# Attention outputs moved by whole groups and pairs of groups, stack reloads in three transfers

## What was changed

The outputs of a group are copied into one tile of 1024 columns, with one such tile for even and one for odd groups, and are stored to memory as they are, in one transfer. For a pair, the denominators, the numerators, the store of the inverses and their spreading over 128 rows are one transfer each. The delays of the schedule are others. The last pair's denominators are read from memory 16 times over, straight into `a_den`, and inverted there, the last 512 columns in four pieces of 128. Stack reloads after the first two groups read rows 0 to 111 in one transfer (the spare rows 48 to 63 are filled with ones in memory), q one more of 2 rows. Loads of x and stores of results take two tiles at a time, with three buffers of two tiles for four of one. In the diff, "..." stands for lines left out; removed functions are in full above.

```diff
@@ -83,12 +85,12 @@
             for r, part in enumerate(order):
                 rows = src[first:first + PAIR * HD, part, SEQ * bt:SEQ * (bt + 1)].rearrange("(c d) n -> d c n", d=HD)
                 sp.dma_start(to[n, SIDE * side + r * HD:SIDE * side + (r + 1) * HD, :, :], rows).then_inc(laid, 16)
-    for side in range(2):
-        to = scratch["sk"][n, SIDE * side + STACK:SIDE * side + ROWS, :, :].rearrange("a c (t q) -> a (c t) q", q=P)
-        sp.dma_start(to, ones[:].broadcast_to([PARTS, PAIR * QT, P])).then_inc(laid, 16)
-
-
-LAYING = 2 * 2 * 3 + 2
+    for name, first, rows in (("sk", STACK, SPARE), ("sq", STACK, SPARE), ("sk", SIDE + STACK, PARTS)):
+        to = scratch[name][n, first:first + rows, :, :].rearrange("a c (t q) -> a (c t) q", q=P)
+        sp.dma_start(to, ones[0:rows].broadcast_to([rows, PAIR * QT, P])).then_inc(laid, 16)
+LAYING = 2 * 2 * 3 + 3
 def load_stacks(sp, scratch, to_q, to_k, n, loaded):
@@ -97,6 +99,18 @@
         for side in range(2):
             rows = slice(SIDE * side, SIDE * side + ROWS)
             sp.dma_start(to[rows, :, :].bitcast(F32), src[n, rows, :, :]).then_inc(loaded, 16)
+def reload_k(sp, scratch, to_k, n, loaded):
+    rows = slice(0, SIDE + STACK)
+    sp.dma_start(to_k[rows, :, :].bitcast(F32), scratch["sk"][n, rows, :, :]).then_inc(loaded, 16)
+def reload_q(sp, scratch, to_q, n, loaded):
+    for rows in (slice(0, SIDE + STACK), slice(SIDE + STACK, SIDE + ROWS)):
+        sp.dma_start(to_q[rows, :, :].bitcast(F32), scratch["sq"][n, rows, :, :]).then_inc(loaded, 16)
 def stack_views(tensors):
@@ -149,6 +163,11 @@
         if m >= 2:
             sp.wait_ge(s.done, s.at[m - 2, NP - 1] + 1)
+        if m >= AHEAD:
+            rows = slice(0, SIDE + STACK)
+            sp.dma_start(s.q[m % 2][rows, :, :].bitcast(F32), s.scratch["sq"][m, rows, :, :]).then_inc(s.loaded[m % 2], 16)
+            sp.dma_start(s.k[m % 2][rows, :, :].bitcast(F32), s.scratch["sk"][m, rows, :, :]).then_inc(s.loaded[m % 2], 16)
+            return
         for side in range(2):
             rows = slice(SIDE * side, SIDE * side + STACK)
             sp.dma_start(s.of_side(m, side)[rows, :, :].bitcast(F32), s.scratch["sq"][m, rows, :, :]).then_inc(s.loaded[m % 2], 16)
@@ -786,33 +805,43 @@
 GATE_AT = 2 * NS
-DELAYS = {"move": 1, "gather": 5, "invert": 9, "keep": 10, "spread": 14, "divide": 20, "high": 20, "low": 22}
-NEAR_DELAYS = {"move": 1, "gather": 4, "invert": 7, "keep": 8, "spread": 11, "divide": 15, "high": 15, "low": 17}
-LAST_DELAYS = {"move": 1, "gather": 2, "invert": 3, "keep": 3, "spread": 4, "divide": 5, "high": 5, "low": 6}
-
-
-def part_copied_at(n, half):
+PAIR_DELAYS = {"gather": 4, "invert": 8, "keep": 9, "spread": 11,
+               ("divide", 0): 15, ("high", 0): 15, ("low", 0): 17, ("divide", 1): 18, ("high", 1): 18, ("low", 1): 20}
+NEAR_DELAYS = {"gather": 3, "invert": 5, "keep": 6, "spread": 7,
+               ("divide", 0): 10, ("high", 0): 10, ("low", 0): 11, ("divide", 1): 11, ("high", 1): 11, ("low", 1): 13}
+def copied_at(n, half):
     return NS * n + LAST_STEP[half] + LATE
-def part_schedule():
+def output_schedule():
     stages, tiles = {}, {}
-    for n in range(N_GROUPS):
-        last = n == N_GROUPS - 1
...
+    for n in range(N_GROUPS - 1):
+        at = copied_at(n, 1)
+        stages.setdefault(at + 1, []).append((n, "store"))
+        if n % 2:
+            for stage, delay in (NEAR_DELAYS if n == N_GROUPS - 3 else PAIR_DELAYS).items():
+                stages.setdefault(at + delay, []).append((n, stage))
+        if n % HG == HG - 1:
+            for half in range(2):
                 for j in range(TILES):
-                    tiles.setdefault(at + (7 + j if last else 24 + 3 * half + 2 * j), []).append(QT * (n // HG) + TILES * half + j)
...
-        oout = [b.sb(f"a_oout{half}", [P, BANK]) for half in range(2)]
-        num = [[b.sb(f"a_num{u}{half}", [P, BANK]) for half in range(2)] for u in range(2)]
-        flat = [b.sb(f"a_flat{half}", [P, FLAT]) for half in range(2)]
-        den = [b.sb(f"a_den{half}", [P, BANK]) for half in range(2)]
+        oout = [b.sb(f"a_oout{u}", [P, SEQ]) for u in range(2)]
+        num = [b.sb(f"a_num{u}", [P, SEQ]) for u in range(2)]
+        flat, den = b.sb("a_flat", [P, FLAT]), b.sb("a_den", [P, SEQ])
...
-            def move(n, half):
-                sp.wait_ge(o_copied, 2 * n + half + 1)
...
+            def rows_of(n, first, columns):
+                heads = scratch["o"][n - 1:n + 1, :, columns].rearrange("g (j r) n -> (g j) r n", r=2 * HD)
+                return heads[:, first:first + HD, :]
+            def store_outputs(n, columns):
+                sp.dma_start(scratch["o"][n, :, columns], oout[n % 2][:, columns]).then_inc(o_stored[n % 2], 16)
+            def gather(n):
+                pair = n // 2
+                for u in range(2):
+                    sp.wait_ge(o_stored[u], 16 * (pair + 1))
+                if pair:
+                    sp.wait_ge(inv_stored, 16 * pair)
+                sp.dma_start(flat[:], rows_of(n, HD, slice(0, SEQ))[:, 0, :].rearrange("h (c t) -> h c t", t=FLAT)).then_inc(flat_loaded, 16)
+                if pair >= 2:
+                    sp.wait_ge(normed, 2 * (pair - 1))
+                sp.dma_start(num[pair % 2][:], rows_of(n, 0, slice(0, SEQ))).then_inc(num_loaded, 16)
+            def keep_inverse(n):
+                sp.wait_ge(inverted, n // 2 + 1)
+                sp.dma_start(scratch["inv"][n // 2].rearrange("h (c t) -> (h c) t", t=FLAT), flat[:]).then_inc(inv_stored, 16)
+            def spread(n):
+                pair = n // 2
+                sp.wait_ge(inv_stored, 16 * (pair + 1))
+                if pair:
+                    sp.wait_ge(divided, 2 * pair)
+                else:
+                    sp.wait_ge(gated, 1)
+                sp.dma_start(den[:], scratch["inv"][pair].rearrange("h (o n) -> h o n", o=1).broadcast_to([2 * HG, HD, SEQ])).then_inc(inv_loaded, 16)
+            def load_last(half):
+                columns = slice(BANK * half, BANK * (half + 1))
+                sp.wait_ge(o_stored[0], 16 * (N_GROUPS // 2))
+                sp.wait_ge(o_stored[1], 16 * (N_GROUPS // 2 + half))
+                if half == 0:
+                    sp.wait_ge(normed, NORMED)
+                sp.dma_start(den[:, columns], rows_of(N_GROUPS - 1, HD, columns)).then_inc(last_loaded[half], 16)
+                sp.dma_start(num[1][:, columns], rows_of(N_GROUPS - 1, 0, columns)).then_inc(last_loaded[half], 16)
+            def load_x(p):
+                c = p % PAIR_BUFS
+                if p >= PAIR_BUFS:
+                    sp.wait_ge(added, 2 * (p - PAIR_BUFS) + 2)
+                sp.dma_start(xt[c][:], x[2 * P * p:2 * P * (p + 1), :].rearrange("(t p) d -> p t d", p=P)).then_inc(x_loaded[c], 16)
+            def store(p):
+                c = p % PAIR_BUFS
+                sp.wait_ge(added, 2 * p + 2)
+                sp.dma_start(out[2 * P * p:2 * P * (p + 1), :].rearrange("(t p) d -> p t d", p=P), res[c][:]).then_inc(stored[c], 16)
             sp.dma_start(wo_raw[:], wout.rearrange("(c p) n -> p c n", p=P)).then_inc(wo_loaded, 16)
-            for i in range(TILE_BUFS):
-                load_x(i)
+            for p in range(PAIR_BUFS):
...
-                if step in (1, FOURS + 1, NS - 2) and searched:
+                if step in (FOURS, NS - 2) and searched:
                     search.load(sp, searched.pop(0))
-                if step == 0:
-                    if n and n + 1 < N_GROUPS:
+                if step in (0, 1) and n and n + 1 < N_GROUPS:
+                    loaded = keep["qk_loaded"][(n + 1) % 2]
+                    if step == 0:
                         sp.wait_ge(st_done, NU * n)
+                        reload_k(sp, scratch, ks[(n + 1) % 2], n + 1, loaded)
+                    else:
                         sp.wait_ge(search.stored, STORES * (n + 2))
-                        load_stacks(sp, scratch, qs[(n + 1) % 2], ks[(n + 1) % 2], n + 1, keep["qk_loaded"][(n + 1) % 2])
+                        reload_q(sp, scratch, qs[(n + 1) % 2], n + 1, loaded)
...
+            act.wait_ge(proj_done, N_TILES - QT)
+            for c in range(TILES):
+                act.wait_ge(divided, NORMED + c + 2)
+                nc.scalar.activation(onh[1][:, 1, P * c:P * (c + 1)], num[1][:, BANK + P * c:BANK + P * (c + 1)], ACT.Copy).then_inc(chunk_high, 1)
         @block.vector
         def _(dve):
             def copy_o(n, half):
                 dve.wait_ge(av_done, NS * n + LAST_STEP[half] + 1)
-                if n:
-                    dve.wait_ge(moved[half], 16 * HG * n)
...
+                if n >= 2:
+                    dve.wait_ge(o_stored[n % 2], 16 * (n // 2))
+                nc.vector.tensor_copy(oout[n % 2][:, BANK * half:BANK * (half + 1)], o_ps[half][:]).then_inc(o_copied, 1)
+            def invert(n):
+                dve.wait_ge(flat_loaded, 16 * (n // 2 + 1))
+                nc.vector.reciprocal(flat[:], flat[:]).then_inc(inverted, 1)
```

(174 more changed lines are left out.)

2 lines of the change are left out of this document (1 added, 1 removed).

## What the kernel has to compute

```python
def reference(x, w_qkv, w_out, W1, B1, W2, B2, LN_G, LN_B):
    xn = layernorm(x)
    # attention: 16 heads of 16 features, causal, softmax over keys
    q, k, v = split(xn @ w_qkv)
    scores = where(causal, q @ k.T / sqrt(16), NEG)
    s = (softmax(scores) @ v) @ w_out
    # feed-forward: 6 blocks, 256 -> 1024 -> 256, residual, layernorm between
    y = xn
    for i in range(6):
        y = gelu(y @ W1[i].T + B1[i]) @ W2[i].T + B2[i] + y
        if i < 5:
            y = layernorm(y) * LN_G[i] + LN_B[i]
    return x + s * silu(y)
```

## The kernel as it stood

| what | value |
|---|---|
| time, median of 3 runs | 1749.15 us (1745.37 to 1750.45) |
| the profiled execution's own time | 1748.1 us |
| its span in the profile | 1746.4 us |
| granted TensorE clock, mean | 0.969 |
| attention stage | from 1344 us to the end, 403 us |
| in that stage: DMA | 49.44 MB, mean 123 GB/s, 50.6% of 16 engines |
| transfers of outputs there (`a_num<-a_oout`, `denominators<-a_oout`) | 128 and 128, of 32 KB and 2 KB |
| `a_flat<-denominators`, `inverses<-a_flat` | 16 and 16, of 16 KB |
| `a_den<-inverses` | 128, of 32 KB; 8 issues take 3.6 us of SyncE's queue |
| stack reloads there | 56, of 400 KB, four to a group |
| VectorE reciprocal, 128x32 | 348 ns |

### One profiled run, no edit

The page is one execution under the profiler, slowest core; times in us unless marked ns, Lnnn a source line. Parts: engine busy times, 40 slices in busy tenths (PEclk is TensorE's granted clock), DMA queues, the critical chain, the costliest instruction groups (busy, mean ns, idle before and its releaser), DMA issues. The chain is left out here.

```text
span 1746.4 us, 29192 instructions
## 1 busy us (share of the span) xinstructions
PE 1642.2 (94%) x11024; PEld 1326.3 (76%) x11024; DVE 1152.9 (66%) x2884; ACT 855.7 (49%) x1163; POOL 317.2 (18%) x306
## 2 busy tenths in 40 slices
PE   6989999999999999999999999999998988898993
PEld 5879988888889888898888888889896433344442
DVE  7736777777777777777776777675554765465622
ACT  3444444444444444444443444344444976586871
POOL 1021111111111111111111111111102223223342
PEclk9989999999999999999999999999998998898996
DMA  8858334334021020020200200221103556664433
GB/s 278 306 180 210 88 87 92 85 87 87 7 46 26 7 49 14 16 50 13 49 8 22 49 8 13 37 77 22 41 1 79 123 135 127 136 172 122 133 86 91
DMA packets 81037, 142.20 MB, mean 81 GB/s; under 512 B 19200, under 2 KB 54272, under 8 KB 74112
## 3 DMA queue, kind: packets, MB, share of 16 engines
q1 hardware_dynamic: 80896, 140.33, 31.8%
HBM read 109.34 MB, written 51.90 MB: 92 GB/s over the span
## 5 line engine op out<-in xcount | busy, mean ns | idle before, releaser
L626 ACT ACTIVATE m_hid<-m_h_ps,m_b1s 128x512 f32<-128x512 f32 x384 | 264.7, 689 | 696.9 <-PE m_h_ps L729 676.8
L692 DVE TENSOR_TENSOR m_hidl<-m_hid,m_hidh 128x512 fp32r<-128x512 f32 x384 | 282.7, 736 | 271.3 <-ACT m_hidh L629 270.2
L981 ACT ACTIVATE a_prob<-a_st_ps 128x1024 f32<-128x1024 f32 x288 | 278.9, 1023 | 90.0 <-PE a_st_ps L1060 86.4
L742 PE MATMUL m_y_ps<-shared,m_hidh 128*128 128x256 f32 x1536 | 283.7, 283 | 0.0
L729 PE MATMUL m_h_ps<-m_xth,shared 128*128 128x512 f32 x768 | 275.6, 400 | 6.3 <-issue 3.9
L593 POOL TENSOR_TENSOR xres<-xres,m_b2s 128x1024 f32<-128x1024 f32 x48 | 132.8, 2767 | 745.0 <-DVE xres L645 745.0
L629 ACT ACTIVATE m_hidh<-m_h_ps,m_b1s 128x512 fp32r<-128x512 f32 x384 | 260.7, 679 | 0.0
L742 PEld LDWEIGHTS m_y_ps<-shared,m_hidh 128*128 128x128 f32 x1536 | 247.4, 189 | 14.6
L742 PE MATMUL m_y_ps<-w2h,m_hidh 128*128 128x256 f32 x768 | 217.0, 283 | 0.0
L742 PE MATMUL m_y_ps<-shared,m_hidl 128*128 128x256 f32 x768 | 215.6, 281 | 0.0
L742 PE MATMUL m_y_ps<-w2l,m_hidh 128*128 128x256 f32 x768 | 214.3, 279 | 0.0
(11 more groups left out here) (112 smaller groups left out, 2658.5 us busy)
## 6 DMA issues: line engine op xcount, KB each, us to landing
shared<-q_stacks SPq DMA_DIRECT2D x32, 400.0 KB
shared<-k_stacks SPq DMA_DIRECT2D x32, 400.0 KB
q_stacks<-q_parts SPq DMA_DIRECT2D x96, 128.0 KB
k_stacks<-k_parts SPq DMA_DIRECT2D x96, 128.0 KB
mk<-k_stacks SPq DMA_DIRECT2D x32, 384.0 KB, 10.5
mq<-q_stacks SPq DMA_DIRECT2D x22, 384.0 KB, 5.1
q_parts<-mq SPq DMA_DIRECT2D x16, 512.0 KB, 4.3
k_parts<-mk SPq DMA_DIRECT2D x16, 512.0 KB, 3.8
```

Of the source, the lines that this page charges most:

```text
L626: nc.scalar.activation(hid[n % 2][:], h_ps[n % 2][:], ACT.Gelu, bias=b1s[i % 2][:, k:k + 1])
L692: nc.vector.tensor_tensor(hidl[n % 4][:], hid[n % 2][:], hidh[n % 4][:].bitcast(F32), ALU.subtract).then_inc(low_done, 1)
L742: m = nc.tensor.matmul(y_ps[:, j, :], h[n % 4][:, j * P:(j + 1) * P], w[par][:, k, :], start=(k == 0 and j % 2 == 0 and h is hidh and w is ...
L981: nc.scalar.activation(to, scores, ACT.Exp).then_inc(exp_done, 1)
```

## A guess before measuring

The prediction took VectorE's 63.3 us of waits for inverses and denominators to stall the attention stage, otherwise paced by exponentials and matmuls. It summed 1749 - 34 (waits) - 4 (tail) = 1711 us, range 1690 to 1737 us.

## Timing with the edit

The kernel now needs 2.3% less time.

The changed kernel takes 1707.99 us (1706.21 to 1708.58, 4 runs) against 1748.5 us (1745.37 to 1750.45, 4 runs) for the kernel before: a ratio of 0.9768, 95% interval 0.9751 to 0.9785, or 40.5 us less. The profiled execution has a span of 1706.1 us.

The account below looks back on a forecast made before the run.

Parts of the forecast that it names:

- The sum: Whole kernel: 1749 - 34 - 4 = 1711 us, with 34 us won from VectorE's waits and 4 us net after the last steps.
- What bounds the stage: Attention stage: stalls begin at VectorE's waits for spread inverses and gathered denominators; maxima, output copies and TensorE's next matmuls stand behind.
- The size of that term: VectorE's waits in the attention stage: 63.3 us less 25 gives 38 us, of which 34 us counted as gain.
- The step that failed: SyncE's queue, attention stage: issues fall to 6 for a pair, waits for gathers and inverses halve; part of the 34 us.
- the stacks grow by an eighth: Stack reloads: about 12 MB added on 49 MB, at a DMA share of half, counted among the added bytes.
- Fewer issues: SyncE's queue: 52 issues for a pair, some 24 us in order, become 6, about 3 us.
- The second output tile: Output copies: the buffer, free before only when the previous group's moves landed, gets a whole group more; no separate size.
- Waiting left over: Inverses stored right after a stack reload: some 3 us of waiting at each of seven pairs, with gathers about 25 us.
- The tail: End of the kernel: two memory hops of about 2 us go, reciprocals over 512 columns come in; 4 us net gain.
- The other side: Added bytes make inverses miss the shorter delays by 10 us per pair, 70 us for 63: about 1760 us; slower 0.07.

## Afterwards

### Why the time was forecast right and its cause wrong

In this section the steps are the part of the attention stage from its first scores to its last product with the values, and the tail is what follows, the last pair's way to the output.

The main cause of the 40.5 us: the stack reloads went from four transfers of 50 rows, each within one half of the 128 partitions (rows 0 to 49 or 64 to 113), to transfers of 112 rows that reach into both halves. With that the rate inside a reload rose from 184 to 263 GB/s, and the output transfers that queue behind them landed sooner: a store of inverses behind a reload took 18.06 us before and 8.48 us after. With this part alone (the reloads, with their order and the loads for the search of maxima) the kernel before took 1710.8 us; with these reloads cut by rows so that each transfer stays in one half it took 1734.2 us, and cut by columns into as many transfers 1708.0 us. So 26 us are shown to be the reach over both halves.

- **The sum.** 1711 us were forecast from 34 us in the steps and 4 us in the tail; 1708.0 were measured. The profiles give 32.2 us in the steps and 9.2 us in the tail.
- **What bounds the stage.** That VectorE's waits for inverses and denominators hold up the maxima and with them TensorE was right: with 8.1 us of these waits in the steps (new reloads alone) the steps took 341.4 us, with 24.8 us (old reloads, new way of the outputs) 359.2 us, with 42.7 us (before) 373.4 us. That small transfers are slow because they stand behind the reloads was right too.
- **The size of that term was luck.** The forecast took 63.3 us of waits, left 25 and counted 34 of the difference for the steps. Only 42.7 of the 63.3 us stand in the steps; 20.6 belong to the last pair, in the tail. And 9.4 us were left, not 25. The two errors cancel: 33.3 us of waits went from the steps, which became 32.2 us shorter.
- **The clock** had no term in the sum. Of the 32.2 us, TensorE's idle time gave 19.1; the other 13.1 are the same 2743 matmuls, in 320.2 us for 333.3, as the granted clock over the steps rose from 0.91 to 0.97 with fewer stalls.
- **The step that failed** is this one: "The change takes the issues to 6 for a pair ... and halves the number of waits" as the source of the 34 us, with the stack reloads counted only as a cost ("the stacks grow by an eighth"). The reloads were the lever on the very queue that the prediction had named. Undoing them alone in the changed kernel cost 21 us, while the outputs' part alone won 18 us (its profile: 14.2 us in the steps and 9.5 in the tail, in an execution 3 us faster than its median). The prediction looked at bytes and number of transfers and not at the rate: inside a reload the kernel before showed 184 GB/s at a DMA share of 0.67. Such a share was taken for spare room; with more engines busy (a share of 0.98, rows cut as 48 and 2) the rate was no higher, 180 GB/s.
- **Fewer issues.** The forecast charged the old way with 24 us of SyncE's queue for a pair. That was right in size but not in effect. In the kernel before, with its longer delays, its 52 issues for a pair cost almost nothing once the reload was fast (1710.8 us, against 1708.0 us for the whole change). In the changed schedule it mattered: with its output transfers cut into 53 again it took 1757.2 us, which does not tell the number of issues from the shape of the pieces.
- **The second output tile** was counted among the gains and brings nothing: with one tile the changed kernel took 1705.8 us.
- **Waiting left over.** Of the 9.4 us that are left, none is for gathers; VectorE's reciprocals of the gathered denominators had no idle time before them. The inverses still land late behind a reload (8.48 us), and the spread behind one took 13.41 us: VectorE waited 4.3 us for it, in the one stall that is left, at 1544 us.
- **The tail.** 4 us net were forecast and 9.2 measured. Two hops through memory went as expected. The forecast had put the last pair's 20.6 us of waits into the term of the steps. It also missed that in the kernel before SyncE had 8 issues for each half's moves and 8 for its spread, among those for x and results: the last 512 columns were copied at 1714.8 us but their first move was issued at 1720.3 us (in the changed kernel they were copied at 1686.4 us and their store was issued at 1687.1 us). The reciprocals over 512 columns came as expected, 3.35 us in one piece and 0.95 us for each piece of 128. With the new reloads alone the tail was 29.9 us, with the outputs' part alone 25.6 us; how the gain in the tail divides between these causes was not tried.
- **The other side.** That the added bytes would make the inverses miss the shorter delays, for about 1760 us, did not come about: 62 MB went in 362 us at a share of 0.58, where 49 MB had taken a share of 0.51.

### What to carry to other kernels

When small transfers wait behind a large one, look at the large one's rate before counting the small ones: the reload ran at 184 GB/s in one shape and at 263 in another. Try giving one large transfer rows in both halves of the partitions, even at the price of carrying unused rows between them; here cutting such a transfer by columns cost nothing and cutting it by rows at row 64 cost 26 us. Fewer and larger output transfers paid where the schedule left no room for more (49 us) and hardly where it did (3 us), so time each part of a combined change alone before naming what won.

### What the runs showed of the hardware

- The rate inside the stack reloads depended on which partitions a transfer covers, not on how busy the DMA engines look. Rows of one half: 184 GB/s at a share of 0.67 (50 rows), 180 GB/s at a share of 0.98 (48 rows) and 197 to 214 GB/s at 1.02 to 1.04 (64 and 48 rows); rows 0 to 111: 263 GB/s at 0.96 to 0.99. A full DMA share was no sign of a full rate. The Trainium skill, on the page "SBUF — State Buffer", section "Door 1: The DMA port swizzle", says that partitions 0 to 63 reach 8 of 16 ports, with about 218 GB/s as their limit, and that the other half reaches the other 8. The traces agree for one half (at most 214 GB/s in the stretches shown); that these ports are what is shared was not seen in them, only that reach over both halves makes the rate. The same page's section "Can I just issue two DMAs to hit both halves?" says that two transfers at once, one on each half, were only 6% faster than one. The traces agree: queued one behind the other on the two halves, the old reload ran at 184 GB/s and the reload cut at row 64 at 197 to 214 GB/s.
- A transfer of 50 rows kept the share at 0.67, one of 48 rows at 0.98, at the same rate. The Trainium skill, on the page "DMA: Bandwidth & Descriptors", section "Why a DMA increments its semaphore by 16 and not by 1", gives a transfer as many engines as the largest divisor of its rows up to 16: by that rule, as an estimate, 10 of 16 (0.63) for 50 rows and all 16 for 48. The shares of 0.67 and 0.98 agree. Using all of them alone gained nothing: with 48 and 2 rows the kernel took 1755.5 us, 8 us more than before.
- A stall of TensorE cost more than its idle time: over the steps the granted clock was 0.91 with 40.1 us of idle time and 0.97 with 20.9 us, and the same 2743 matmuls took 333.3 and 320.2 us. With the new reloads alone it was 0.96 with 19.2 us, and they took 322.2 us.
